# First chunk's gates and key products during the first inverse, and the sixth tile's taps on GpSimd, in a fused gated-delta block

### What is the reference?

```python
h = layernorm(x) * (1 + ca) + sa                       # sa, ca, ga ... = silu(c) @ wmod
qkv = silu(conv4(h @ W_qkv.T))                         # causal, 4 taps, per channel
z = h @ W_z.T;  beta = sigmoid(h @ W_b.T)
g = -exp(A_log) * softplus(h @ W_a.T + dt_bias)        # cumulated within a chunk
# per head and chunk
M = where(slow, (k_beta @ k.T) * decay, 0)             # decay = exp(g_i - g_j)
Ainv = solve_triangular(eye + M, eye, lower=True)
v_t, k_cum = Ainv @ v_beta, Ainv @ (k_beta * exp(g))
def step(state, x):
    attn = where(low, (q_i @ k_i.T) * dec_i, 0)
    v_new = v_i - kc_i @ state
    out_i = (q_i * exp(g_i)) @ state + attn @ v_new
    state = state * exp(g_last) + k_dec.T @ v_new
    return state, out_i
out = (norm_weight * rmsnorm(out) * silu(z)) @ W_out.T
x = x + ga * out
x = x + gb * ffn(layernorm(x) * (1 + cb) + sb)         # ternary weights
```

### What was edited?

The steps `kq.0`, `gate.0`, `mask.0`, `nt.0` (key products, gates, mask and their product for chunk 0) and `z.0` move from slot -1 into the fill's slots in which the first inverse runs. The ladder of chunk 0 moves between the tiles behind the inverse, slot -1 is written by hand, and chunk 0's value product `y` is done there instead of in slot 0. The three taps of the sixth tile of the first group (`POOL_TILE`) are done by GpSimd, each as a multiplication into `st` (free at that time) and an addition. In the earlier slots `p0.3` and `p1.3` stand behind `ln`, `ab`, `dg` and `dexp`, and `modulation` stands behind `inv.1`. The modulation's columns go to `o_ps` instead of `gb_ps`, a turn of tile `2 * CT - 1` uses the bank `tr`, and the first x store is issued one slot earlier.

```diff
--- before.py
+++ after.py
@@ -55,23 +55,25 @@
         "F.q", "C.yo", "A.vb", "J.y5", "F.d", "A.tr1", "A.t2", "A.qn", "A.p1", "J.x5", "A.silu", "A.dg", "A.vc", "C.rho", "C.fw"]
 FILL_STEPS = (
     "p0.0 logits p1.0 decay p0.1 p1.1 t0.0 t1.0 t2.0",
-    "gates t0.1 t1.1 t2.1 silu.0 silu.1 split p0.2 p1.2 tr0.0 tr1.0 taken dk tr0.1 tr1.1 p0.3",
-    "dm ln t0.2 t1.2 ab p1.3 dg t2.2",
-    "dexp ntd silu.2 p0.4 p1.4 t0.3 t1.3 t2.3 silu.3 tr0.2 tr1.2 gneg",
-    "t0.4 t1.4 t2.4 p0.5 p1.5 silu.4 tr0.3 tr1.3 modulation inv.0 inv.1 inv.2",
-    "p0.6 p1.6 tr0.4 tr1.4 t0.5 t1.5 t2.5 silu.5 inv.3 inv.4 qn inv.5",
-    "p0.7 p1.7 tr0.5 tr1.5 inv.6 inv.7",
+    "gates t0.1 t1.1 t2.1 silu.0 silu.1 split p0.2 p1.2 tr0.0 tr1.0 taken dk tr0.1 tr1.1",
+    "dm ln t0.2 t1.2 ab dg t2.2 dexp p0.3 p1.3 ntd",
+    "silu.2 p0.4 p1.4 t0.3 t1.3 t2.3 silu.3 tr0.2 tr1.2 gneg",
+    "t0.4 t1.4 t2.4 p0.5 p1.5 silu.4 tr0.3 tr1.3 inv.0 inv.1 modulation inv.2",
+    "p0.6 p1.6 tr0.4 tr1.4 t0.5 t1.5 t2.5 silu.5 kq.0 gate.0 mask.0 inv.3 inv.4 qn inv.5 nt.0",
+    "p0.7 p1.7 tr0.5 tr1.5 z.0 inv.6 inv.7",
     "inv.8 inv.9 inv.10",
     "xt t0.6 t1.6 t2.6 silu.6 p0.8 p1.8 tr0.6 tr1.6",
-    "t0.7 t1.7 t2.7 silu.7 p0.9 p1.9 tr0.7 tr1.7 t0.8 t1.8 t2.8 silu.8",
+    "expand.0 t0.7 t1.7 t2.7 silu.7 p0.9 tr0.7 tr1.7 y4.0 t0.8 t1.8 t2.8 x4.0 silu.8 p1.9 y5.0 x5.0",
+    "y.0 p0.10 tr0.8 t0.9 t1.9 tr1.8 t2.9 p1.10 silu.9",
 )
+POOL_TILE = CT + 5
 FFN0 = G * NC - NC
 
 
 def steps(s):
 
 
-    if s < -1:
+    if s < 0:
         for step in FILL_STEPS[s + FILL].split():
             name, _, i = step.partition(".")
             yield name, (1, int(i or 0)) if name in ("inv", "dk", "dm", "ln", "ab", "dg", "dexp", "ntd", "qn", "xt") else CT + int(i or 0)
@@ -84,10 +86,10 @@
         kind, name = step.split(".")
         if kind == "C":
             x = s - 1 if name in ("og", "ot", "yo", "fw") else s
-            if 0 <= x < SLOTS:
+            if 0 <= x < SLOTS and (x, name) != (0, "y"):
                 yield name, x + NC
         elif kind == "J":
-            if 0 <= s + 1 < SLOTS:
+            if s + 1 < SLOTS:
                 yield name, s + 1 + NC
         elif kind == "F":
             if s >= FFN0 - 1:
@@ -241,6 +243,7 @@
         s_pro = {k: sem("pro_" + k) for k in (
             "stat", "mv", "rstd", "xn", "tr", "hT", "csil", "mod", "modc0", "modc", "ba", "ba_sb", "dtb", "abs", "exp", "ln",
             "var", "spa", "exa", "g", "lnb", "gcs", "gcs_sb", "gl", "glob", "gate", "zero", "mask", "half", "split")}
+        tap_ready = sem("tap_ready")
         proj_ready, proj_taken, conv_step, conv_done, silu_done, tr_mm, tr_done = (sem(k) for k in (
             "proj_ready", "proj_taken", "conv_step", "conv_done", "silu_done", "tr_mm", "tr_done"))
         lnk_done, kabs_done, abias_done, wpre_done, wdec_done, qn_done = (sem(k) for k in (
@@ -271,7 +274,7 @@
             return p1 if hf == 1 and a <= 2 * CT + 1 else l2
 
         def turn_bank(a, hf):
-            return l0 if hf == 1 and a < 2 * CT else tr
+            return l0 if hf == 1 and a < 2 * CT - 1 else tr
 
         def bank_t(p):
             return l2 if p < 2 else kq_ps
@@ -373,7 +376,7 @@
                     sp.wait_ge(nt_stored, n * 16)
                     sp.dma_start(blk[:, :, :].rearrange("p j i -> p (j i)"),
                                  nt_dram.rearrange("a (b j) i -> (a b) (j i)", b=NB)).then_inc(blk_loaded, 16)
-                if c == 6 and 1 <= n <= G:
+                if c == (5 if n == 1 else 6) and 1 <= n <= G:
                     sp.wait_ge(inv_step, n * INV)
                     x_store(x_dram, xu, 0, x_stored[0])
                     sp.wait_ge(xtu_ready, n)
@@ -420,7 +423,7 @@
             def mod_cols(cols):
                 for t in cols:
                     for kt in range(KT):
-                        m = pe.matmul((l0 if t < 4 else gb_ps)[:, t:t + 1], wmod_sb[:, kt, t * P:(t + 1) * P], csil[:, kt:kt + 1],
+                        m = pe.matmul((l0 if t < 4 else o_ps)[:, t:t + 1], wmod_sb[:, kt, t * P:(t + 1) * P], csil[:, kt:kt + 1],
                                       start=(kt == 0), stop=(kt == KT - 1))
                 m.then_inc(s_pro["mod"], 1)
 
@@ -547,7 +550,7 @@
                         pe.wait_ge(silu_done, a + 1)
                         if t == 2:
                             pe.wait_ge(dtmp_ready, 2 * n)
-                    pe.wait_ge(tr_done, 2 * a + hf - (a < 2 * CT))
+                    pe.wait_ge(tr_done, 2 * a + hf - (a < 2 * CT - 1))
                     src = kq[:, par, t, :] if t < 2 * KG else vtmp[:, :]
                     for j in range(4):
                         m = pe.transpose(turn_bank(a, hf)[:, j * C:(j + 1) * C], src[:, tok(4 * hf + j)], ident)
@@ -568,8 +571,6 @@
             def diagonal_gates(n):
                 par = n % 2
                 pe.wait_ge(s_rows, 48 * n)
-                if n > 1:
-                    pe.wait_ge(s_pro["modc0"], 2)
                 pe.wait_ge(z_taken, max((n - 1) * NC + 2, NC))
                 rb = rows[:, par, :].rearrange("p (h b i) -> p h b i", h=VG, b=NB)
                 for hf, bk in enumerate((gb_ps, tr)):
@@ -587,7 +588,8 @@
                 g, c = divmod(u, NC)
                 par, ring = g % 2, u % 2
                 if name == "gate":
-                    pe.wait_ge(s_pro["modc0"], 2)
+                    if g == 1 and c == 0:
+                        pe.wait_ge(dtmp_ready, 2)
                     pe.wait_ge(s_rows, 48 * g)
                     z_wait(pe, u)
                     if c == 2 and g < G:
@@ -653,6 +655,7 @@
                 elif name == "y":
                     pe.wait_ge(x5_ready, u + 1)
                     if c == 0:
+                        pe.wait_ge(s_pro["modc0"], 2)
                         pe.wait_ge(y_ready, u)
                         pe.wait_ge(tr_done, 2 * (g + 1) * CT)
                     else:
@@ -770,7 +773,7 @@
             def modulation():
                 act.wait_ge(s_pro["mod"], 3)
                 act.activation(gab[:, :, :], p0[:, :].rearrange("p (a n) -> p a n", a=2), ACT.Copy).then_inc(s_pro["gate"], 1)
-                act.activation(modc[:, 6:10], gb_ps[:, 6:10], ACT.Copy).then_inc(s_pro["modc0"], 1)
+                act.activation(modc[:, 6:10], o_ps[:, 6:10], ACT.Copy).then_inc(s_pro["modc0"], 1)
 
             def gate_factors():
                 act.wait_ge(s_pro["gcs_sb"], 2)
@@ -968,10 +971,25 @@
                 elif name == "fw" and g == G and c % 2 == 1:
                     rstd_of(2 + c // 2)
 
+            def tile_step(name, a):
+                n, par, t, col = place(a)
+                k = int(name[1])
+                pool.wait_ge(conv_done, a)
+                if k == 0:
+                    pool.wait_ge(proj_taken, 2 * a + 2)
+                else:
+                    pool.wait_ge(conv_step, (a - CT) * 2 + k)
+                taps = st[:, :, :, :].rearrange("p a h i -> p (a h i)")
+                pool.tensor_scalar(taps, raw[:, a % 2, k:k + S], cw[:, col, k:k + 1], None, ALU.mult).then_inc(tap_ready, 1)
+                pool.wait_ge(tap_ready, k + 1)
+                pool.tensor_tensor(acc[:, a % 2, :], acc[:, a % 2, :], taps, ALU.add).then_inc(conv_step if k < 2 else conv_done, 1)
+
             for s in slots():
                 for name, i in steps(s):
                     if name in ("expand", "gate", "rho", "fw"):
                         chunk_step(name, i)
+                    elif name in ("t0", "t1", "t2") and i == POOL_TILE:
+                        tile_step(name, i)
                     elif name == "dg":
                         n = i[0]
                         if n == 1:
@@ -1094,6 +1112,8 @@
                 k = int(name[1])
                 if k == 0:
                     dve.wait_ge(proj_taken, 2 * a + 2)
+                    if a == POOL_TILE + 1:
+                        dve.wait_ge(conv_done, a)
                 else:
                     dve.wait_ge(conv_step, (a - CT) * 2 + k)
                 dve.scalar_tensor_tensor(out=acc[:, a % 2, :], in0=raw[:, a % 2, k:k + S], scalar=cw[:, col, k:k + 1], in1=acc[:, a % 2, :],
@@ -1340,7 +1360,8 @@
             for s in slots():
                 for name, i in steps(s):
                     if name in ("t0", "t1", "t2"):
-                        tile_step(name, i)
+                        if i != POOL_TILE:
+                            tile_step(name, i)
                     elif name == "inv":
                         inverse(*i)
                     elif name in ("dk", "dm", "ab", "dg", "ntd", "qn"):
```

### What did one profiled run look like?

One profiled execution on the slowest core, in us unless ns is written; L12 is line 12 of the kernel. 1 busy time (PEld: TensorE's weight loads), 2 busy tenths in 40 slices (PEclk: granted clock), 3 DMA queues, 4 the chain that ended last, 5 costly groups with the idle time before them and its releaser, 6 DMA issues. The chain is left out here.

```text
span 1265.7 us, 27541 instructions
## 1 busy us (share of the span) xinstructions
PE 1172.4 (93%) x9742; PEld 818.9 (65%) x9742; DVE 974.7 (77%) x2599; ACT 918.9 (73%) x2374; POOL 369.3 (29%) x283
## 2 busy tenths in 40 slices
PE   5857999999999999999999999999999998889998
PEld 4424666666666666667666666666666676667777
DVE  4785799867995799778985799578985798678653
ACT  4848878887788877897788887887887786634321
POOL 1003223332233332333323333322332233333300
PEclk9988999999999999999999999999999998999999
DMA  4204100321004200401013100410022102410000
GB/s 152 67 21 85 28 20 10 78 42 43 10 10 89 59 10 10 89 27 43 10 29 91 39 9 10 94 39 26 10 69 35 34 2 69 86 49 2 9 10 18
DMA packets 131112, 51.60 MB, mean 41 GB/s; under 512 B 103296, under 2 KB 123584, under 8 KB 130976
## 3 DMA queue, kind: packets, MB, share of 16 engines
q1 hardware_dynamic: 130976, 49.83, 17.1%
HBM read 35.99 MB, written 13.83 MB: 39 GB/s over the span
## 5 line engine op out<-in xcount | busy, mean ns | idle before, releaser
L967 POOL TENSOR_TENSOR rho<-msq,half 128x4 f32<-128x4 f32 x64 | 65.6, 1026 | 720.2 <-DVE msq L1198 720.2
L1099 DVE SCALAR_TENSOR_TENSOR acc<-raw,cw,acc 128x1024 f32<-128x1024 f32 x192 | 262.5, 1369 | 2.5
L542 PE MATMUL l<-hT,wp 128*128 128x512 f32 x472 | 225.9, 602 | 4.3 <-ACT acc L808 4.3
L542 PEld LDWEIGHTS l<-hT,wp 128*128 128x128 f32 x472 | 85.8, 194 | 72.0 <-issue 65.3
L693 PE MATMUL p<-wo,ogT 128*128 128x256 f32 x512 | 127.5, 392 | 0.0
L616 PE MATMUL gb_ps<-wz,hT 128*128 128x512 f32 x256 | 127.1, 619 | 0.0
L963 POOL TENSOR_TENSOR qe<-kq,qe 128x512 f32<-128x512 f32 x64 | 109.2, 1706 | 32.1 <-ACT qe L864 32.1
L956 POOL TENSOR_TENSOR xt<-xtc,cst 128x512 f32<-128x512 f32 x64 | 105.7, 1651 | 0.7 <-DMA xtc<-xt_scratch 0.2
L956 POOL TENSOR_TENSOR xm<-xc,cst 128x512 f32<-128x512 f32 x64 | 81.4, 1272 | 82.8 <-DMA xc<-x_scratch 76.1
L826 ACT ACTIVATE v<-tr,kabs 128x128 f32<-128x128 f32 x240 | 68.8, 371 | 49.5 <-PE tr L553 49.3
L1150 DVE TENSOR_TENSOR prod<-blk,xu 128x126 f32<-128x126 f32 (+35 forms) x488 | 100.3, 247 | 1.1
(11 more groups left out here) (233 smaller groups left out, 2525.7 us busy)
## 6 DMA issues: line engine op xcount, KB each, us to landing
wp<-wqkvT SPq DMA_DIRECT2D x64, 128.0 KB, 2.2
wz<-wzT SPq DMA_DIRECT2D x8, 512.0 KB, 4.6
nt_scratch<-xtu SPq DMA_DIRECT2D x8, 512.0 KB, 5.1
blk<-nt_scratch SPq DMA_DIRECT2D x8, 512.0 KB, 3.5
wo<-woutT SPq DMA_DIRECT2D x8, 512.0 KB, 3.6
x_scratch<-xu SPq DMA_DIRECT2D x8, 384.0 KB, 4.9
xt_scratch<-xtu SPq DMA_DIRECT2D x8, 384.0 KB, 5.3
xc<-x_scratch SPq DMA_DIRECT2D x8, 384.0 KB, 4.8
```

Source lines behind the costliest of these rows:

```text
L542: m = pe.matmul(proj_bank(a, hf)[:, :], wp[:, kt, t, :], hT[:, kt, hf * 512:hf * 512 + 512], start=(kt == 0), stop=(kt == KT - 1))
L1099: dve.scalar_tensor_tensor(out=acc[:, a % 2, :], in0=raw[:, a % 2, k:k + S], scalar=cw[:, col, k:k + 1], in1=acc[:, a % 2, :], op0=ALU.mul ...
```

### How fast was the old version?

| | kernel before |
|---|---|
| time, median (lowest to highest) | 1265.91 us (1263.3 to 1266.51) |
| the profiled execution: its time, its span | 1267.49 us, 1265.7 us |
| busy TensorE, VectorE, ScalarE, GpSimd | 93%, 77%, 73%, 29% |
| mean granted TensorE clock | 0.987 |
| TensorE busy, 60 to 80 / 80 to 100 / 100 to 120 us | 14.53 / 8.38 / 14.76 us of 20 |
| VectorE busy, the same stretches | 14.81 / 19.82 / 11.57 us of 20 |
| ScalarE busy, the same stretches | 14.30 / 9.09 / 15.25 us of 20 |
| GpSimd busy, the same stretches | 0.00 / 3.32 / 3.84 us of 20 |

### Did it help?

New time over old: 1.0087, so slower.

| | before | after |
|---|---|---|
| time, median of 15 (lowest to highest) | 1265.57 us (1263.3 to 1275.44) | 1277.69 us (1270.32 to 1280.96) |
| ratio of times | | 1.0087, 95% interval 1.0073 to 1.01 |
| the profiled execution's span | 1265.7 us | 1276.9 us |
| busy TensorE, VectorE, ScalarE, GpSimd | 93%, 77%, 73%, 29% | 92%, 76%, 72%, 30% |

What follows compares the result with a forecast made beforehand. In the fill no engine is full; VectorE's inverse, the transfers behind it and ScalarE's evictions and activations form the path. 7.5 us gained, less 1.5, plus 1, is about 7 us: 1259 us, between 1254 and 1265.

Steps and rivals of the forecast that it cites:

- The frame: Whole kernel: TensorE is nearly always busy from chunk 1 on, so the fill's gain should reach the end almost whole.
- That the inverse would wait at the new key product: Fill, VectorE: inverse half done by 75 us, waits until about 83 us, ends near 93 us, 1 to 2 us later.
- the taps, put at 15 us: Fill, GpSimd: sixth tile's three taps start at 63.4 us or a little before, take 15 us, end near 78 us.
- The undisturbed length of the taps: GpSimd: 3.4 us per addition of 1,024 columns, half that per one-input multiplication, from 1.71 us per 512-column product.
- That the inverse alone would carry the delay: Fill: the only delay counted was the inverse's later end, 1.5 us; behind it ScalarE serves only tiles and the ladder.
- That 24.5 us instead of 32 would lie between the inverse's end and chunk 1's gates: Behind the inverse: ScalarE has only tiles and the ladder to serve before chunk 1's exponential, which gives 7.5 us.
- a gain of 1 us: First full slot: chunk 0's value product moved out of it, counted as plus 1 us.
- The strongest way to the other side: Fill: GpSimd and VectorE slow one another, taps take 25 us, inverse waits some 10 us more; about 1269 us.

### Why was the prediction wrong?

The prediction was 1259 us, between 1254 and 1265, faster with 0.72 and slower with 0.09. The kernel took 1277.69 us against 1265.57 us before, and was slower. The main cause is the sixth tile's taps on GpSimd: they take 20.5 us, and the order of steps puts the tile's silu, chunk 0's gates and mask, and a VectorE product in the middle of the inverse behind them. With nothing but the taps put back on VectorE, the kernel took 1265.47 us, 12.2 us less; with the taps left on GpSimd and only the silu put behind the gates and the mask, it took 1269.02 us, 8.7 us less. The second cause is the new place of chunk 0's ladder of small products between the tiles: with the ladder, its value product and the bank of a turn put back, it took 1270.45 us, 7.2 us less, and with both put back 1259.39 us.

- **The frame, that what the fill gives or takes reaches the end whole: right.** Chunk 1's gate exponential came 11.1 us later, and the span was 11.2 us longer.
- **That the inverse would wait at the new key product for silu, table load, gates and mask: right in its mechanism, mis-sized.** The product was forecast at 83 us and the inverse's end at 93 us; they were at 89.4 and 100.5 us. The stretch from the taps' end to the product was as forecast (84.5 to 89.4, against 78 to 83 us). The term that failed is the taps, put at 15 us: they took 20.5 us. About 1 us more of the 7.5 us by which the inverse's end was missed is in the sum itself: a product forecast at 83 us, two products (1.3 us) and 9.5 us of inverse give 94 us, not 93 us.
- **The undisturbed length of the taps: nearly right, but by luck.** The multiplication was put at half the addition, 1.7 us, because it has one input. With VectorE idle, a multiplication of 1,024 columns by one scalar for each partition takes 2.85 us on GpSimd. The addition was put at 3.4 us and takes 2.35 us: it was scaled from a mean of 1.71 us over 64 GpSimd products of 512 columns, which run from 1.27 us to 3.33 us each. The two errors cancel, and three pairs with the short gaps between them are 16.2 us when nothing disturbs them.
- **What was left out of the 15 us: GpSimd and VectorE slow one another.** This is the other 4.3 us. In the changed kernel one addition took 5.07 us instead of 2.35 and one multiplication 4.18 instead of 2.85; a VectorE instruction of 0.17 us took 2.32 us. The forecast had this only as its worst case. In the kernel before, with only the taps moved to GpSimd, the inverse was stretched by 6.0 us for 3.92 us removed, and the time was 1269.84 us (1.0 to 1.004 of before). With the ladder in its old place, having the taps on GpSimd instead of VectorE cost 11.1 us (1270.45 against 1259.39 us). No kernel with these taps on GpSimd was faster than the kernel before. The Trainium skill, "SBUF — State Buffer", section "SBUF: two separate sides", says that GpSimd and VectorE share a pair of ports under an exclusive lock: of a GpSimd instruction that reads SBUF and a VectorE instruction with two SBUF inputs, or in a 2-port mode, the one that starts first has the pair for the whole instruction and the other waits. The traces agree for the additions: while the addition of 5.07 us stood open from 72.68 us, fourteen two-input instructions of VectorE ran at their usual length (0.46 to 0.48 us a pair) until 75.46 us; then VectorE's small scalar instruction took 2.32 us and ended together with the addition, which had needed just these 2.3 us. For the multiplications they agree only in part: during the two of 2.93 and 2.98 us a single pair of VectorE's instructions was stretched (to 1.18 us from 0.34 us, and to 1.25 us from 0.42 us), and the pairs behind it ran at their usual length while the multiplication went on. What decides which engine goes first was not found out.
- **That the inverse alone would carry the delay: incomplete.** With only the product moved behind the inverse, the inverse was 8.5 us shorter, and the time was still 1278.13 us, for ScalarE stood 17.0 us at the same taps, which now took 25.6 us, and copied the inverse out 11 us after its end. With the silu put behind the gates instead, the time fell to 1269.02 us.
- **That 24.5 us instead of 32 would lie between the inverse's end and chunk 1's gates: wrong, and the larger miss.** They were 34.0 us, 9.5 us more than forecast; the later end of the inverse was 7.5 us off. The forecast added up what ScalarE has to do. It left out that each rung of the ladder goes from one engine to the next, and that VectorE's steps of it stood ahead of a tile's taps: VectorE idled 4.51 us for a TensorE product of 0.45 us, and another 4.37 us at chunk 0's value product, which had been counted as a gain of 1 us. With the ladder behind the tiles, where it was before, the stretch was 28.2 us, and 28.7 us with the taps on VectorE too. So the part that works gave 3.2 us here, not 7.5 us. The rest of its gain at chunk 1's gates, 2.5 us, came from a start of the inverse at 61.9 us instead of 67.5 us, less 3.1 us for what was added to the inverse. How much of the ladder's 7.2 us is the order, how much the bank shared by two turns, and how much the value product, was not taken apart by runs; the wait on the shared bank is 1.57 us of the 4.51 us.
- **The clock.** In the 30 us behind the inverse TensorE was granted 0.78 of its clock in the kernel before (90 to 120 us), 0.66 in the changed kernel (100 to 130 us) and 0.77 with the ladder put back (100 to 130 us). Each is a mean over parts at the full and at the lower level (2.4 and 1.2 GHz). In the changed kernel a projection of four products took 3.78 us behind TensorE's waits at the turns and the ladder, and 1.88 us later on. So some of the ladder's loss may be the clock's; no run separates this from the waits that it follows.
- **The strongest way to the other side was named as much of what happened,** slow taps and a longer wait, but with 1269 us: the gain of 7.5 us behind the inverse was kept in full there, so that the taps were the only loss.

The forecast number, 1259 us, happens to be what the change gives without its two losing parts. That is no support for the forecast, which counted on both.

### What carries over to other kernels?

Work that is moved to a slower engine must be judged by what stands behind it in the queues of all engines, until the point where its result is needed: here 3.92 us of work, made 20.5 us long on an engine that had been idle, cost 12.2 us, and 8.7 us of these came back when one ScalarE step was moved. Find every queue in which a step waits for it, since freeing one of two waits can change nothing, as it did here. Put a step whose input comes over two or three engines (a ladder, a turn) behind work that the same engine could do meanwhile, and price elementwise work on GpSimd by a row of the same operation with VectorE busy as it will be.

### What did the runs show that was not expected?

- A GpSimd multiplication by a scalar for each partition (one input, 128x1024, f32) takes 2.85 us with VectorE idle, and the addition of two such tiles 2.35 us. The Trainium skill, "GPSIMD Engine Reference", section "Engine selection", calls one-input work on GpSimd roughly line-rate. This trace does not agree: the one-input multiplication was the slower of the two.
- With VectorE running without a pause beside it, one such multiplication took 9.30 us; with VectorE idle for its last part, one took 4.18 us. Yet two others that began beside VectorE's stream took only 2.93 and 2.98 us. What makes the difference is not shown.
- The inverse began sooner in every kernel with the new order of the earlier slots (first update at 61.0 to 66.7 us in one execution each, against 67.5 and 69.9 us in the two kernels with the old order). VectorE was done with the fifth tile's taps at 62.1 us before and at 62.6 us after the change, so between these two the sooner start is the wait of 5.08 us at the modulation, which no longer stands ahead of the inverse. No run moved the modulation alone.
